# Attention over head groups: transposes two groups back, values three, factors and small work at other places of the cycle

## The chip, the core and the metric

The program runs on one core of a Trainium2 chip. Five engines work side by side: TensorE (PE; matmuls, with weight loads as PEld), VectorE (DVE), ScalarE (ACT), GpSimd (POOL) and SyncE (SP, which starts DMA transfers). Each works through its own list in the order in which the code gives it, and semaphores make one wait for another. TensorE writes to PSUM, the others read it there. The metric is the time of one execution on the device in microseconds; less is better.

## The reference

The input x has 16 sequences of 256 tokens with 128 features. Two layers follow, each with a residual sum. The first is a recurrent layer with gates. The second sends each token to 2 of 8 experts, and each expert is an attention with 16 heads of 8 features over its whole sequence; the two results are weighted by the token's gates.

```python
x = x + xlstm(layernorm(x))      # pre = x@W+b; i, f, o, z; scan over 256 tokens; out / rms(out) * scale
# second layer, with x normalized:
h = relu(layernorm(x @ rW1.T + rb1) * ln_g + ln_b)
probs = softmax(h @ rW2.T + rb2)             # 8 experts
tp, ti = top_k(probs, 2); tp = tp / tp.sum(-1, keepdims=True)
for e in range(8):                            # out = sum over experts
    q, k, v = heads(x @ qW[e].T + qb[e]), heads(x @ kW[e].T + kb[e]), heads(x @ vW[e].T + vb[e])
    p = softmax(q @ k.T / sqrt(8))            # 256 x 256, each of 16 heads
    out += (heads_back(p @ v) @ oW[e].T + ob[e]) * gate[e]
x = x + out
```

## The kernel before

All is in fp32 but for the masks. The 16 heads make 8 groups (p = 0 to 7) of two heads h, so there are 16 x 8 = 128 groups, n = 8b + p. Every group holds all eight experts' features of its two heads: a mask in q keeps the features of each token's expert of rank r (0 or 1), so that one matmul with 64 rows gives the scores of a head. Each group goes through these steps, and a cycle of the main loop does a different step for each of several groups:

- TensorE projects q and k (into PSUM ps_m) and v (ps_v); VectorE adds bias and mask to q (`q_evac`, L614) and evicts v (`v_evac`, L619), ScalarE evicts k (`k_evac`, L361).
- `scores` (L844): 16 matmuls in the trace, into ps_s of rank 0 and of rank 1.
- `maxes` (L625, VectorE): the negative maxima by rank. `exp` (L368, ScalarE): four exponentials by rank with their sums in den.
- `factors` (L633 and L636, VectorE): 1/den times the token's gate, for one rank. `scaled` (L232, GpSimd): prob times the factor, two halves by rank.
- `to_keys` (L856, TensorE): eight transposes by rank, as 4 for each of two halves, into ps_t, which has room for one rank; `to_sbuf` (L374, ScalarE) copies each half to probT.
- `values` (L868, TensorE): probT times v, into ps_v. `masked` (L642, VectorE) multiplies by the mask, `summed` (L242, GpSimd) adds both ranks.
- For a whole sequence `project` (L877 and L883) multiplies the sums of its eight groups by o_w in ps_m, `finished` (L646) adds that to x, and SyncE writes the sequence out.

In cycle n TensorE does the scores of n, the projections of n + 1, the transposes of n - 1 and the values of n - 2; VectorE masks n - 3. ps_v holds in turn the projected v, the values of a group and the small matmuls of other stages; ps_m is shared likewise. So the order matters on each engine, and the code sets it by hand: one `cycle(b, p, q2, q1, q0)` for each engine. Its last three arguments are the later sequences whose small work is put between: routing and masks of b + 1 (q2), gates and scans of the recurrent layer for b + 2 (q1), first normalization of b + 3 (q0). That work is spread over p = 0 to 7: forget and input gates in p = 1, routing's transposes in p = 2, the router's hidden layer in p = 3, logits and first choice (L579 to L585) in p = 4, second choice in p = 5, gates (L593 to L601) in p = 6, masks and the transposed hidden state in p = 7, normalization by rms and residual sum (L222, GpSimd) in p = 0. `project` stands in p = 2 of the next sequence, `output_z` in p = 3. The loop runs b = 1 to 12; sequences 0, 13, 14 and 15 are written out, with the first steps of sequences 0 to 2 ahead and the last groups' steps behind.

prob has four buffers (two groups of two ranks), v_m four, probT four. VectorE does `factors` for rank 0 of group n late in cycle n and for rank 1 of group n - 1 between the two maxima of cycle n. ScalarE does most small work between exponentials of rank 0 and of rank 1.

## Time and profile before

| | |
|---|---|
| median of 3 runs | 1173.4 us (1172.22 to 1174.45) |
| the profiled execution | 1166.48 us |
| its span, first to last instruction | 1164.7 us |
| TensorE busy | 1082.0 us |
| VectorE busy | 954.0 us |
| ScalarE busy | 864.6 us |
| GpSimd busy | 701.3 us |

The page has busy times, the chain that ended last, groups of instructions with their mean time, and DMA. Matmuls are pipelined and their ends are modelled, so a busy TensorE is not one at its peak. The views used below are the list of waits, stretches of time with each engine's busy time in them, and timelines: rows in order of time, where equal instructions are merged (x16), with the idle time before the first of them and what ended it. Engines that are off the path that sets the end may wait at no cost. DMA moves 7.78 MB in all, nearly all of it at the start.

### The profile page before, as it was taken

What the parts mean: (1) busy time and instruction counts of PE and PEld (TensorE: products, weight loads), DVE (VectorE), ACT (ScalarE), POOL (GpSimd) and SP (SyncE); (2) the same over time, 40 slices, a digit from 0 to 9 for tenths busy, and PEclk for the clock granted to TensorE, in tenths of its full rate; (3) what the DMA queues carried; (4) which work ended last, traced back from release to release, by engine and by line L of the source; (5) the groups of instructions that cost most, each with busy time, mean ns of one, the idle gap of its engine ahead of it and who ended that gap; (6) DMA issues with size and microseconds to landing.
All of it is one profiled execution on the core that took longest, in us unless ns stands there. A gap on an engine that the chain in (4) does not pass through costs nothing.

```text
span 1164.7 us, 26297 instructions
## 1 busy us (share of the span) xinstructions
PE 1082.0 (93%) x8144; PEld 817.5 (70%) x8144; DVE 954.0 (82%) x2228; ACT 864.6 (74%) x2949; POOL 701.3 (60%) x784
## 2 busy tenths in 40 slices
PE   3599999999999999999999999999999999999997
PEld 2466767777676776767677677686767767677775
DVE  5898888888789887888888888888888878878653
ACT  2378778687777868778677777867778677777874
POOL 1366666565566756666565566756566565666654
PEclk9999999999999999999999999999999999999999
DMA  5000000000000000000000000000000000000000
GB/s 179 1 1 1 6 1 0 5 0 5 0 5 0 0 5 0 5 0 0 5 0 5 0 5 0 0 5 0 5 0 0 5 1 6 1 6 1 1 6 5
DMA packets 9478, 7.78 MB, mean 7 GB/s; under 512 B 1880, under 2 KB 8160, under 8 KB 9440
## 3 DMA queue, kind: packets, MB, share of 16 engines
q1 hardware_dynamic: 9008, 7.04, 1.8%
q8 instruction: 21, 0.34, 0.1%
q10 hardware_dynamic: 432, 0.26, 0.1%
q14 instruction: 17, 0.14, 0.0%
HBM read 5.20 MB, written 2.10 MB: 6 GB/s over the span
## 4 chain that ended last, share of the span: by engine, by line
PE 64%; DVE 13%; issue 11%; POOL 7%; ACT 5%; DMA 0%; DVEq 0%; POOLq 0%; ACTq 0%
PE ps_v L868 16%; PE ps_s L844 15%; PE ps_t L856 13%; POOL prob L232 5%; PE ps_m L883 5%; ACT prob L368 4%; PE ps_m L827 3%; PE ps_v L833 3%; PE ps_m L828 3%; DVE negmax L625 2%; DVE q_m L614 2%; DVE run_n L496 1%; PE ps_v L774 1%; PE ps_v L803 1%; POOL o_sum L242 1%
## 5 line engine op out<-in xcount | busy, mean ns | idle before, releaser
L232 POOL TENSOR_TENSOR prob<-prob,fac 128x512 f32<-128x512 f32 x512 | 533.0, 1062 | 271.9 <-DVE fac L636 270.0
L368 ACT ACTIVATE prob<-ps_s,negmax 128x256 f32<-128x256 f32 x1024 | 473.2, 485 | 166.0 <-DVE negmax L625 166.0
L625 DVE TENSOR_REDUCE negmax<-ps_s 128x4 f32<-128x1024 f32 x256 | 312.4, 1221 | 26.0 <-PE ps_s L844 21.3
L856 PE MATMUL ps_t<-ident,prob 128*128 128x128 f32 x2048 | 285.5, 277 | 29.1 <-ACT probT L374 24.7
L374 ACT ACTIVATE probT<-ps_t 128x512 f32<-128x512 f32 x512 | 282.7, 618 | 22.2 <-PE ps_t L856 18.7
L856 PEld LDWEIGHTS ps_t<-ident,prob 128*128 128x128 f32 x2048 | 227.3, 141 | 70.1 <-POOL prob L232 45.1
L844 PE MATMUL ps_s<-k_m,q_m 64*128 64x256 f32 x2048 | 262.7, 393 | 6.5 <-ACT prob L368 4.5
L868 PE MATMUL ps_v<-probT,v_m 128*64 128x256 f32 x2048 | 258.2, 396 | 0.9 <-DVE o_m L642 0.8
L844 PEld LDWEIGHTS ps_s<-k_m,q_m 64*128 64x128 f32 x2048 | 183.8, 187 | 84.3 <-ACT prob L368 46.4
L368 ACT ACTIVATION_READ_ACCUMULATOR prob<-ps_s,negmax 128x1 f32 x1024 | 223.8, 219 | 0.0
L868 PEld LDWEIGHTS ps_v<-probT,v_m 128*64 128x64 f32 x2048 | 139.2, 140 | 84.0 <-issue 27.1
L242 POOL TENSOR_TENSOR o_sum<-o_m 128x256 f32<-128x256 f32 x128 | 92.7, 724 | 112.3 <-DVE o_m L642 112.3
L642 DVE TENSOR_TENSOR o_m<-ps_v,mask 128x512 f32<-128x512 f32 x128 | 87.9, 687 | 74.2 <-PE ps_v L868 69.4
L614 DVE SCALAR_TENSOR_TENSOR q_m<-ps_m,q_b,mask 128x512 f32<-128x512 f32 x128 | 95.0, 742 | 1.1 <-PE ps_m L828 1.1
L827 PE MATMUL ps_m<-x_cur,q_w 128*128 128x256 f32 x256 | 83.1, 406 | 0.0
L833 PE MATMUL ps_v<-v_w,x_cur 128*128 128x128 f32 x512 | 78.5, 276 | 0.0
L828 PE MATMUL ps_m<-x_cur,k_w 128*128 128x256 f32 x256 | 76.6, 381 | 0.0
L633 DVE RECIPROCAL fac<-den 128x4 f32<-128x4 f32 x256 | 42.9, 168 | 36.4 <-ACT prob L368 36.2
L213 POOL TENSOR_TENSOR rs<-ve,mhalf 128x2 f32<-128x2 f32 x48 | 33.6, 699 | 60.7 <-DVE ve L463 60.7
L361 ACT ACTIVATE k_m<-ps_m,k_b 128x256 f32<-128x256 f32 x128 | 60.9, 476 | 12.3 <-DVE q_m L614 10.6
L833 PEld LDWEIGHTS ps_v<-v_w,x_cur 128*128 128x128 f32 x512 | 67.9, 193 | 0.2
L883 PE MATMUL ps_m<-o_w,o_sum 128*128 128x128 f32 x512 | 59.8, 275 | 0.0
(102 smaller groups left out, 950.4 us busy)
## 6 DMA issues: line engine op xcount, KB each, us to landing
out<-xs SPq DMA_DIRECT2D x16, 128.0 KB, 1.8
xs<-in_x SPq DMA_DIRECT2D x1, 768.0 KB, 10.1
q_w<-in_qW SPq DMA_DIRECT2D x1, 512.0 KB, 5.8
k_w<-in_kW SPq DMA_DIRECT2D x1, 512.0 KB, 6.6
v_w<-in_vW SPq DMA_DIRECT2D x1, 512.0 KB, 7.4
v_b<-in_vb SPq DMA_DIRECT2D x1, 512.0 KB, 8.2
o_w<-in_oW SPq DMA_DIRECT2D x1, 512.0 KB, 8.8
w_gates<-in_W ACTq DMA_DIRECT2D x1, 256.0 KB, 2.6
```

What stands on the lines that cost most here:

```text
L232: pool.tensor_tensor(pr, pr, bc(fac[:, u * 4 + 2 * h:u * 4 + 2 * h + 2], T), ALU.mult).then_inc(s["scaled_ready"], 1)
L368: act.activation(prob[u][:, c * T:(c + 1) * T], ps_s[r][:, c * T:(c + 1) * T], ACT.Exp, bias=negmax[:, u * 4 + c:u * 4 + c + 1], accum_out ...
L374: act.activation(probT[2 * (p % 2) + r][:, h * 512:(h + 1) * 512], ps_t[h][:, :], ACT.Copy).then_inc(s["pT_ready"], 1)
L614: dve.scalar_tensor_tensor(tile2(q_m[p % 2][:, :]), qp, q_b[:, p:p + 1], tile2(seq(mask, b, 2 * T)), ALU.add, ALU.mult).then_inc(s["q_read ...
L625: dve.tensor_reduce(negmax[:, u * 4:u * 4 + 4], ps_s[r][:, :].rearrange("p (c k) -> p c k", c=4), AX.X, ALU.max, negate=True).then_inc(s[" ...
L827: pe.matmul(ps_m[:, 0:T], q_w[:, p * 128:(p + 1) * 128], x_cur[:, :], start=True, stop=True)
L828: pe.matmul(ps_m[:, T:2 * T], k_w[:, p * 128:(p + 1) * 128], x_cur[:, :], start=True, stop=True).then_inc(s["qk_ps"], 1)
L833: last = pe.matmul(ps_v[:, c * 128:(c + 1) * 128], x_cur[:, c * 128:(c + 1) * 128], v_w[:, p * 128:(p + 1) * 128], start=True, stop=True)
L844: last = pe.matmul(ps_s[r][:, h * 512 + j * T:h * 512 + (j + 1) * T], q_m[p % 2][64 * h:64 * h + 64, r * T + j * 128:r * T + (j + 1) * 128 ...
L856: last = pe.transpose(ps_t[h][:, c * T + j * 128:c * T + (j + 1) * 128], prob[2 * (p % 2) + r][:, h * 512 + j * T + c * 128:h * 512 + j * ...
L868: last = pe.matmul(ps_v[64 * h:64 * h + 64, r * T:(r + 1) * T], v_m[p % 4][:, c * 128 + 64 * h:c * 128 + 64 * h + 64], probT[2 * (p % 2) + ...
L883: last = pe.matmul(ps_m[:, half * 128:(half + 1) * 128], o_sum[:, p * T + half * 128:p * T + (half + 1) * 128], o_w[:, p * D:(p + 1) * D], ...
```

## The change

- TensorE's transposes in cycle n are those of group n - 2, its values those of n - 3; VectorE masks n - 4, GpSimd sums n - 4. prob gets eight buffers and v_m eight, with the factors' tables twice as long.
- `factors` does both ranks of n - 1 with two instructions at the end of VectorE's cycle n, in front of the pieces that the list below leaves behind it. `scaled` does both ranks behind it, at the end of GpSimd's cycle.
- VectorE's small work is placed anew: both choices in p = 4, gates in p = 5, the first normalization's moments in p = 6 and its product in p = 7, the scans in p = 3. The residual sum goes from GpSimd to VectorE (p = 0). Behind the factors stand the moments of x in p = 0, half of the forget gate's reciprocals in p = 2, `finished` in p = 3, and the denominators' reciprocals in p = 5 and 6.
- ScalarE does gates, hidden state and choices behind rank 1's exponentials, two small exponentials ahead of rank 0's.
- TensorE's `output_z` goes from p = 3 to p = 2, `project` from p = 2 to p = 3. The tail gets one more group's transposes and values.

VectorE in p = 4 of the sequence that is written out behind the loop, before (evictions of v for p = 5, then stabilizer, denominators, factors, the logits' eviction and the first choice):

```order
L619 TENSOR_TENSOR v_m<-ps_v,v_b 128x256
L496 SCALAR_TENSOR_TENSOR run_n<-run_m,run_n 128x256
L499 SCALAR_TENSOR_TENSOR dn<-g_o,run_n 128x256
L504 RECIPROCAL rdn<-dn 128x64
L633 RECIPROCAL fac<-den 128x4
L636 TENSOR_TENSOR fac<-fac,gate 128x4
L561 TENSOR_TENSOR lg<-ps_m,rb_bc 128x16
L579 TENSOR_REDUCE best<-lg 128x2
L580 TENSOR_TENSOR eq<-lg,best 128x16
```

The same place in the changed kernel, from the same eviction on:

```order
L620 TENSOR_TENSOR v_m<-ps_v,v_b 128x256
L493 SCALAR_TENSOR_TENSOR run_n<-run_m,run_n 128x256
L562 TENSOR_TENSOR lg<-ps_m,rb_bc 128x16
L580 TENSOR_REDUCE best<-lg 128x2
L581 TENSOR_TENSOR eq<-lg,best 128x16
L582 TENSOR_TENSOR eq<-eq,rev 128x16
L583 TENSOR_REDUCE hit<-eq 128x2
L584 TENSOR_TENSOR goh<-eq,hit 128x2x8
L586 SCALAR_TENSOR_TENSOR lg<-goh,lg 128x16
L580 TENSOR_REDUCE best<-lg 128x2
```

Denominators left this cycle, the second choice came in, and the factors (now 128x8) stand behind both choices.

GpSimd in p = 0 and the start of p = 1 of that sequence, before (root of the mean square, running sum, scaling of rank 1 of the last group, scaling of rank 0 of this one, residual sum):

```order
L213 TENSOR_TENSOR rms<-ms,mhalf 128x2 [waits ms_ready]
L242 TENSOR_TENSOR o_sum<-o_m 128x256 [waits om_ready]
L232 TENSOR_TENSOR prob<-prob,fac 128x512 [waits fac_ready]
L232 TENSOR_TENSOR prob<-prob,fac 128x512
L232 TENSOR_TENSOR prob<-prob,fac 128x512 [waits fac_ready]
L232 TENSOR_TENSOR prob<-prob,fac 128x512
L222 TENSOR_TENSOR xs<-xs,h_tok 128x256 [waits h3_ready]
L242 TENSOR_TENSOR o_sum<-o_m 128x256 [waits om_ready]
```

The same place in the changed kernel:

```order
L213 TENSOR_TENSOR rms<-ms,mhalf 128x2 [waits ms_ready]
L239 TENSOR_TENSOR o_sum<-o_m 128x256 [waits om_ready]
L229 TENSOR_TENSOR prob<-prob,fac 128x512 [waits fac_ready]
L229 TENSOR_TENSOR prob<-prob,fac 128x512 x3
L213 TENSOR_TENSOR rs<-ve,mhalf 128x2 [waits ve2_ready]
L239 TENSOR_TENSOR o_sum<-o_m 128x256 [waits om_ready]
```

The four scalings follow one wait and belong to one group; the residual sum is gone from here, and the root for the second normalization comes behind all four.

The diff, cut to its core:

```diff
-        prob = [sb(f"prob{i}", [128, 1024]) for i in range(4)]
+        prob = [sb(f"prob{i}", [128, 1024]) for i in range(8)]
...
             def scaled(n, p, r):
-                u = 2 * (p % 2) + r
-                pool.wait_ge(s["fac_ready"], 2 * n + r + 1)
+                u = 2 * (p % 4) + r
+                if r == 0:
+                    pool.wait_ge(s["fac_ready"], n + 1)
...
-            def factors(n, p, r, b):
+            def factors(n, p, b):
...
-                dve.wait_ge(s["probs_ready"], 8 * n + 4 * r + 4)
-                dve.reciprocal(f, den[:, i:i + 4]).then_inc(s["rden_ready"], 1)
+                dve.wait_ge(s["probs_ready"], 8 * n + 8)
+                dve.reciprocal(f, den[:, i:i + 8]).then_inc(s["rden_ready"], 1)
...
             def cycle(b, p, q2, q1, q0):
                 n = PAIRS * b + p
-                if exists(n - 3):
-                    masked(n - 3, b if p >= 3 else b - 1)
+                if exists(n - 4):
+                    masked(n - 4, b if p >= 4 else b - 1)
...
-                if exists(n - 1):
-                    to_keys(n - 1, (p - 1) % PAIRS, 0)
+                if exists(n - 2):
+                    to_keys(n - 2, (p - 2) % PAIRS, 0)
...
-                if p == 2 and exists(n - PAIRS):
+                if q1 is not None and p == 2:
+                    output_z(q1)
+                if p == 3 and exists(n - PAIRS):
                     project(b - 1)
-                if q1 is not None and p == 3:
-                    output_z(q1)
...
-                if exists(n - 2):
-                    values(n - 2, (p - 2) % PAIRS, n + 2 if exists(n + 1) else n + 1)
+                if exists(n - 3):
+                    values(n - 3, (p - 3) % PAIRS, n + 2 if exists(n + 1) else n + 1)
```

## Rows read from the trace of the kernel before

**Rows 1.** The page, part 1: busy time, share of the span, instructions by engine.
```profile
PE 1082.0 (93%) x8144; PEld 817.5 (70%) x8144; DVE 954.0 (82%) x2228; ACT 864.6 (74%) x2949; POOL 701.3 (60%) x784
```

**Rows 2.** Waits: engine, line, whom it waited for: total us, times, longest.
```profile
POOL prob L232 <- DVE fac L636: 270.0, 209, 4.3
ACT prob L368 <- DVE negmax L625: 166.0, 86, 5.1
...
PEld ps_t L856 <- POOL prob L232: 45.1, 76, 1.7
```

**Rows 3.** Stretches: us, busy (instructions) by engine, granted clock, DMA share, GB/s.
```profile
502.50:511.69 9.19, 7.47 (x58) 5.47 (x56) 8.65 (x22) 6.13 (x22) 5.43 (x6) 1.00 0.00 0
511.69:520.25 8.56, 7.74 (x60) 5.67 (x58) 6.71 (x18) 6.68 (x23) 5.83 (x7) 1.00 0.00 0
520.25:528.19 7.94, 7.77 (x62) 5.79 (x61) 6.52 (x17) 6.56 (x25) 4.39 (x6) 1.00 0.00 0
528.19:535.99 7.80, 7.64 (x59) 5.38 (x57) 6.52 (x15) 7.07 (x26) 6.01 (x8) 1.00 0.00 0
535.99:544.28 8.29, 8.29 (x64) 6.29 (x62) 7.44 (x18) 6.79 (x23) 7.04 (x9) 1.00 0.00 0
544.28:555.75 11.47, 11.47 (x96) 9.62 (x94) 9.60 (x18) 8.62 (x29) 5.57 (x6) 1.00 0.01 2
555.75:564.26 8.51, 8.51 (x66) 6.57 (x64) 7.54 (x20) 5.14 (x18) 5.48 (x7) 1.00 0.04 12
564.26:571.74 7.48, 7.48 (x61) 5.72 (x59) 7.00 (x16) 6.85 (x25) 4.07 (x6) 1.00 0.00 0
571.74:582.57 10.83, 9.11 (x58) 6.11 (x57) 8.65 (x22) 7.62 (x26) 6.57 (x7) 0.84 0.00 0
1126.58:1133.90 7.32, 7.32 (x59) 5.46 (x57) 4.66 (x9) 6.18 (x22) 4.75 (x6) 1.00 0.01 3
```

**Rows 4.** Timeline, plain group: start, us, engine, line, operation [idle before, releaser].
```profile
1129.47 1.04 PE L856 MATMUL ps_t<-ident,prob 128*128 128x128 f32 x8
...
1130.85 1.24 PE L856 MATMUL ps_t<-ident,prob 128*128 128x128 f32 x8
...
1131.43 0.42 PEld L856 LDWEIGHTS ps_t<-ident,prob 128*128 128x128 f32 x4 [0.20 <-POOL prob L232]
```

**Rows 5.** Timeline of VectorE and GpSimd, p = 4 to 6 of one sequence.
```profile
499.93 0.87 DVE L496 SCALAR_TENSOR_TENSOR run_n<-run_m,run_n 128x256 f32<-128x256 f32 x1
...
504.95 0.69 DVE L642 TENSOR_TENSOR o_m<-ps_v,mask 128x512 f32<-128x512 f32 x1
...
509.13 0.16 DVE L579 TENSOR_REDUCE best<-lg 128x2 f32<-128x16 f32 x1
...
510.33 0.18 DVE L633 RECIPROCAL fac<-den 128x4 f32<-128x4 f32 x1
...
510.79 2.04 POOL L232 TENSOR_TENSOR prob<-prob,fac 128x512 f32<-128x512 f32 x2 [1.61 <-DVE fac L636]
```

**Rows 6.** Timeline of TensorE in the same sequence, p = 4 to 2.
```profile
500.40 0.29 PE L812 MATMUL ps_m<-rw,hr_T 128*128 128x16 f32 x2
...
508.46 1.42 PE L856 MATMUL ps_t<-ident,prob 128*128 128x128 f32 x8 [1.58 <-ACT probT L374]
...
518.03 0.41 PE L774 MATMUL ps_m<-ident,goh 128*128 128x128 f32 x2 [0.82 <-DVE goh L601]
...
528.19 2.41 PE L844 MATMUL ps_s<-k_m,q_m 64*128 64x256 f32 x16
...
548.81 1.12 PE L856 MATMUL ps_t<-ident,prob 128*128 128x128 f32 x8
```

**Rows 7.** Cores: span and mean granted clock.
```profile
core 0: 1164.7 us, clock 0.991
```

**Rows 8.** Timeline of TensorE behind the last group.
```profile
1151.35 0.66 PE L856 MATMUL ps_t<-ident,prob 128*128 128x128 f32 x4 [1.21 <-POOL prob L232]
```

**Rows 9.** The source line of a normalization: count, min/median/max ns, first and last start.
```profile
L535 DVE TENSOR_SCALAR x_n<-xs,mv,rs x32: 341/1054/1077, 24.3 to 1034.2; 128x128 f32 x24, 128x128 f32<-128x128 f32 x8
```

More of the change, by code:

```diff
@@ L392, in cycle @@
                 exp(n, p, 0, 3)
+                for c in range(4):
+                    exp(n, p, 1, c)
                 if q1 is not None and p == 1:
                     forget_input(q1)
-                if q1 is not None and p == 3:
+                if q1 is not None and p == 2:
                     output_z(q1)
-                if q1 is not None and p == 2:
-                    input_exp(q1)
                 if q2 is not None and p == 6:
@@ L402, in cycle @@
                     hidden_tokens(q1)
-                for c in range(4):
-                    exp(n, p, 1, c)
-                if q2 is not None and p == 5:
-                    gate_exp(q2)
-                if exists(n - 1):
-                    to_sbuf(n - 1, (p - 1) % PAIRS, 1, 0)
-                    to_sbuf(n - 1, (p - 1) % PAIRS, 1, 1)
+                if exists(n - 2):
+                    to_sbuf(n - 2, (p - 2) % PAIRS, 1, 0)
+                    to_sbuf(n - 2, (p - 2) % PAIRS, 1, 1)
             normed_t(0)
@@ L439, in _ @@
                 cycle(B - 1, p, None, None, None)
-            for r in range(2):
-                for h in range(2):
-                    to_sbuf(LAST, PAIRS - 1, r, h)
+            for n in (LAST - 1, LAST):
+                for r in range(2):
+                    for h in range(2):
+                        to_sbuf(n, n % PAIRS, r, h)
         @block.vector
@@ L667, in cycle @@
                     v_evac(n + 1, (p + 1) % PAIRS)
-                if q1 is not None and p == 0:
-                    normed_in(q1)
+                if q2 is not None and p == 0:
+                    residual(q2)
                 if q2 is not None and p == 1:
-                    moments_mid(q2)
+                    normed_mid(q2)
                 if q1 is not None and p == 2:
@@ L717, in _ @@
             scans(0)
+            stabilized(0)
             denominators(0)
@@ L724, in _ @@
             mean_square(0)
-            hidden_scaled(0)
+            residual(0)
             moments_mid(0)
@@ L760, in _ @@
                 cycle(B - 1, p, None, None, None)
+            masked(LAST - 3, B - 1)
+            factors(LAST, PAIRS - 1, B - 1)
             masked(LAST - 2, B - 1)
-            factors(LAST, PAIRS - 1, 1, B - 1)
             masked(LAST - 1, B - 1)
```

153 lines of the change are left out of this document (83 added, 70 removed).

## The prediction

> **What bounds the kernel now.** I read the engines' busy line first: TensorE 93%, VectorE 82%, ScalarE 74%, GpSimd 60% [rows 1]. TensorE is nearly full, so only its waits can be won. The list of waits comes second: GpSimd's scaling waits 270 us for VectorE's factors, and TensorE's weight loads of the transposes wait 45.1 us for that scaling [rows 2]. The chain is factors (VectorE), scaling (GpSimd), transpose (TensorE), all inside one cycle of a head group. Third, one sequence of eight head groups, cut where each group's scores begin [rows 3]. The rows are groups p = 5, 6, 7, 0, 1, 2, 3, 4, then p = 5 again: 9.19, 8.56, 7.94, 7.80, 8.29, 11.47, 8.51 and 7.48 us, 69.24 for the eight. The reader is to see that p = 1 to 4 have TensorE busy throughout, and that p = 5 to 0 have not.
>
> Fourth, a group of the last sequence, which has no small work of other stages: 7.32 us, the last row of [rows 3]. Its second eight transposes take 1.24 us where the first eight take 1.04, and the weight load between them waits 0.20 for scaling [rows 4]. That row is what the chain costs even where nothing is late. Fifth, p = 5: TensorE stands 1.58 us before the second transposes, and p = 6: 0.82 us before the transposes of the choices [rows 6]. Both start on VectorE in p = 4: its list of small operations ends so late that the next masked product begins at 504.95, 2.45 us after that group's scores began at 502.50 [rows 5, 3].
>
> **The change part by part.**
>
> *Transposes two back, values three.* No operation is added to TensorE, except that the last groups' work goes into the tail. In a group's cycle its transposes now want scaling that VectorE's factors released one cycle earlier. The 0.20 of the plain group goes: 7.32 - 0.20 = 7.12. What is late next there is ScalarE's copy of the first transposes, which ended about 0.1 us before the scaling did; so I take 0.20, with bounds 0.10 and 0.20. In p = 2 the second eight take 1.12 against 1.04 [rows 6] (p = 3 and 4 alike, p = 1 is 0.06 longer), so I take 0.14, 0.08, 0.08, 0.08 there. Projection moves from p = 2 to p = 3 and the output gate from p = 3 to p = 2: only the sum of the two counts. So p = 1: 8.15; p = 2 and 3: 19.98 - 0.16 = 19.82; p = 4: 7.40.
>
> *Factors of both ranks at the cycle's end.* Two instructions go where four stood, and none stands between the two maxima any more: some 0.4 us of VectorE. Scaling becomes 4 x 1.02 = 4.08 us in one piece (two took 2.04), released some 0.46 us after the factors begin (510.33 to 510.79 [rows 5]). It is wanted from 3.0 us into the next cycle's scores until 4.7 (first to last transpose [rows 4]). If factors begin at time F of a cycle of length P, the last quarter is ready at F + 0.46 + 4.08 - P, so there is no wait as long as F is under P + 0.2.
>
> *VectorE's cycle.* Masked product, two maxima, query and value evictions end at about 4.9 us (499.93 is 4.91 after that group's scores [rows 5]). The worst cycle is p = 4. Stabilizing is one operation, 0.46 here since GpSimd stands idle (0.87 in the row, beside the input product): 5.4. The logits' matmul began at 500.40, 5.38 into its group [rows 6], and lasts 0.29, so the logits' eviction starts at 5.5 to 5.7 and ends near 5.7. Choosing twice: six operations took 1.20 where GpSimd stood idle (509.13 to 510.33 [rows 5]); in the new order scaling is over by then, so two times 1.20 gives F = 8.1, against P = 7.40. That is 0.7 past the end, 0.5 past the limit. Scaling ends at 8.1 + 0.46 + 4.08 - 7.40 = 5.24 of p = 5, and the second transposes' last half starts at 5.3 instead of 4.7: p = 5 becomes 7.12 + 0.6 = 7.7. Bounds: 7.12 if logits come sooner, 9.0 if two operations of the choice meet GpSimd and take 0.7 more each, as the normalization does (0.34 and 1.05 [rows 9]).
>
> In the other cycles VectorE's extra work ahead of the factors (0.4 to 3 us) ends within P, and long or slow pieces (two moments, reciprocals) stand behind the factors. Gates move to p = 5, so the choices are ready when p = 6 wants them: 8.56 - 0.82 - 0.21 = 7.53. p = 7 loses the 0.08 of transposes and the 0.17 of a late key eviction (a row at 525.94, not shown): 7.69. The residual sum goes from GpSimd (0.72) to VectorE (about 0.42, as other 128x256 sums there); VectorE pays it inside p = 0, where it ends 0.4 late at the worst, and each cycle begins with 0.5 us in which VectorE waits for the scores.
>
> *ScalarE's small work behind rank 1's exponentials.* Up to 0.8 us per cycle moves behind the last exponential. In p = 0 of before, scores took 2.41 [rows 6] instead of 2.00, since the exponentials stood behind the copies of the hidden state; with 0.26 more in the transposes p = 0 becomes 7.80 - 0.67 = 7.13. What is queued behind the small work is the second pair of transposed copies, wanted 3 us into the next group; ScalarE waited 86 times, 166.0 us in all, for the maxima ahead of a group's exponentials [rows 2], about 1.07 in a plain cycle, which covers it. In p = 7 that cover is used up to 0.3 us; if it fails, it costs that much once a sequence.
>
> *New waits.* VectorE's final sum waits in p = 3 for the projection, which ends about 1.8 us before the group does; only the next masked product is queued behind it: nothing. GpSimd's wait for the value projection in p = 6 stands ahead of the running sum, the copy of the tokens, a root and the scaling; it is met at about 4.4 us and factors come at 6.5: nothing.
>
> **The sum.** 7.7 + 7.53 + 7.69 + 7.13 + 8.15 + 19.82 + 7.40 = 65.4 against 69.24: 3.8 us a sequence. Sequences 1 to 13 give 49. Sequence 0 has the same p = 5 to 7: 2.8. Sequence 14 has only a part of the small work; I take 3.4, bounds 2 and 4.5. The last has seven plain cycles, 1.4. The ends: the tail gets eight more transposes twice and one more set of values, 2 x 0.87 + 1.88 = 3.6, but fills the 1.21 us that TensorE waited there [rows 8]; the first cycles have that much less to do, though ScalarE bounds them. I take a loss of 0.7, bounds -1 and +4. Together 49 + 2.8 + 3.4 + 1.4 - 0.7 = 56.
>
> The clock is the other term. The second p = 5 took 10.83 us at a granted clock of 0.84, the first 9.19 at 1.00: 1.64 us for one fall to the lower of the two levels (1.2 of 2.4 GHz) [rows 3]. Over the run 0.991 is granted, so 0.009 x 1164.7 = 10.5 us are missing, which is six such falls of 0.16 x 10.83 = 1.7 [rows 7]. What went ahead of that one is the stop of 1.58 us in p = 5. With that stop cut to pieces of 0.6 and less I take it that they go: 6 x 1.64 = 9.8. Bounds 0 and 9.8. The same stop stands in the first p = 5 without a fall [rows 6], so the rows alone don't settle it.
>
> The Trainium skill (TensorE: Matmul & The Clock Gate, Part 1: The HAM clock gate) says that the throttled clock is the default, that activity releases it and idleness brings it back. By that rule all falls would go; the row of the first p = 5, with the same idle time at a clock of 1.00, shows that idleness there was not enough by itself.
>
> 56 + 9.8 = 66. The profiled execution took 1166.48 us (span 1164.7), 6.9 under the median of 1173.4; the difference carried over to the median gives 1173.4 - 66 = 1107.
>
> **The rivals.** *The falls stay* (they come from the run of load, not from the stop): 1107 + 10 = 1117. For it: equal stops with and without a fall. Against: all lies on p = 5.
>
> *A new wait takes half.* The maxima wait for a late VectorE, and ScalarE's first copies behind them hold the second transposes. VectorE starts p = 5 0.7 to 1 us late in my walk; if the same happens in four cycles of a sequence at 0.5 us each, 14 x 2 = 28 us come back: 1135. For it: VectorE is 82% busy over all, and 59 of 65 us a sequence would be 91%. Against: operations that met GpSimd get shorter (below).
>
> *Slower: VectorE and GpSimd block each other, in a circle.* The normalization of 128x128 takes 0.34 us at least but 1.05 in the median [rows 9], since scaling runs beside it. If late factors put the 4.08 us of scaling onto the next cycle's small operations, these take 0.7 us more each, and the next factors come later still. It decides from 66 / 14 = 4.7 us a sequence; seven operations at 0.7 in p = 4 to 0 would do (4.9), and with ten, 7 us, it gives 1107 + 14 x 7 = 1205. Against: in my walk scaling ends by 5.3 at the worst and mostly by 4, and small work starts at 4.9.
>
> The Trainium skill (SBUF — State Buffer, section SBUF: two separate sides) has a rule for this: VectorE and GpSimd share one pair of ports as an exclusive lock, and the loser blocks for the whole instruction. By it the circle is possible wherever the two meet; the median of 1.05 beside scaling of 1.02 agrees.
>
> *Not what it says:* if the copies and not the scaling hold the plain group, 0.1 of its 0.2 stays in each of 128 cycles: 13 us, inside the range.
>
> **How the numbers follow.** Forecast 0.62, falls stay 0.14, half taken 0.18, slower 0.04, no change 0.02. The range reaches from 1093 (p = 5 at 7.12 gives 8 us, sequence 14 and the ends the rest) to 1137 (half taken, with 2 us). Faster by over 0.2% (about what a measurement here can tell from no change): 0.94; same 0.02; slower 0.04.
>
> **What would show it.** The stretch of p = 5 at 7.7 with waits of at most 0.6; a plain group at 7.12 with no wait for scaling; p = 0 with scores of 2.0; the normalization near 0.34; granted clock 0.999 or so. Wrong would be a list of waits led, for TensorE, by ScalarE's copies or by scaling with over 1 us in several groups of a sequence, or VectorE's small operations still at 1.05.

## The result: 1111.3 us, ratio 0.948

| | before | after |
|---|---|---|
| median | 1172.8 us (4 runs, 1167.37 to 1174.45) | 1111.3 us (4 runs, 1110.22 to 1112.35) |
| ratio, 95% interval | | 0.9483 (0.9451 to 0.9515) |
| the profiled execution | 1166.48 us | 1110.22 us |
| its span | 1164.7 us | 1108.4 us |

The page of the changed kernel, part 1 (busy time, share, instructions by engine), answers to [rows 1]:

```profile
PE 1061.9 (96%) x8144; PEld 818.3 (74%) x8144; DVE 838.1 (76%) x1988; ACT 855.2 (77%) x2949; POOL 676.3 (61%) x768
```

TensorE's busy time fell by 20 us with the same work: six falls of the clock are gone (9.8 us), and rows that held a wait are shorter; the second transposes of p = 6, for one, went from 1.25 us to 1.11. VectorE's fell by 116 us. Its factors went from 89.5 us in 512 instructions to 46.2 in 256, and 16 residual sums came in with 6.8 us; the rest are operations that got shorter.

The list of waits (engine, line, whom it waited for: total us, times, longest), for [rows 2]:

```profile
POOL prob L229 <- DVE fac L638: 307.2, 113, 6.7
...
ACT prob L364 <- DVE negmax L626: 87.9, 83, 5.0
...
PEld ps_t L865 <- POOL prob L229: 12.3, 34, 1.1
...
PE ps_t L865 <- ACT probT L370: 5.7, 17, 1.1
```

TensorE's wait for scaling went from 45.1 us to 12.3, ScalarE's for the maxima from 166.0 to 87.9. GpSimd waits longer, for factors that come once a cycle.

Stretches, for [rows 3] (us, busy time and instructions of PE, PEld, DVE, ACT and POOL, granted clock, DMA share, GB/s), one sequence from p = 6 to p = 5, then a plain group:

```profile
486.26:493.67 7.41, 7.41 (x60) 5.68 (x58) 6.59 (x17) 6.10 (x22) 6.32 (x8) 1.00 0.00 0
493.67:501.44 7.77, 7.77 (x63) 5.80 (x61) 6.19 (x13) 6.70 (x24) 5.32 (x7) 1.00 0.00 0
501.44:508.99 7.55, 7.30 (x58) 5.46 (x57) 6.85 (x17) 6.77 (x27) 5.04 (x6) 1.00 0.00 0
508.99:517.23 8.24, 8.24 (x64) 6.30 (x63) 5.04 (x10) 7.32 (x27) 6.70 (x9) 1.00 0.00 0
517.23:525.47 8.24, 8.24 (x64) 6.30 (x63) 6.40 (x12) 7.18 (x26) 4.18 (x5) 1.00 0.00 0
525.47:537.14 11.67, 11.67 (x99) 9.99 (x97) 7.74 (x21) 7.83 (x26) 7.04 (x9) 1.00 0.01 3
537.14:544.53 7.39, 7.39 (x61) 5.80 (x59) 5.95 (x15) 4.98 (x19) 2.47 (x4) 1.00 0.05 14
544.53:552.40 7.87, 7.61 (x59) 5.45 (x57) 7.37 (x23) 6.32 (x24) 5.11 (x6) 1.00 0.00 0
1027.63:1034.83 7.20, 7.20 (x59) 5.44 (x57) 4.41 (x7) 6.42 (x24) 4.92 (x6) 1.00 0.01 2
```

The eight sum to 66.14 us against 69.24. TensorE is busy throughout but for p = 0 and p = 5 (0.25 and 0.26 us). No stretch of the loop has a lower clock, where before had six falls; the view of the cores, for [rows 7]:

```profile
core 0: 1108.4 us, clock 1.000
```

Two source lines of VectorE, the normalization (L535 in [rows 9]) and the mean square (count, min/median/max ns, first and last start):

```profile
L536 DVE TENSOR_SCALAR x_n<-xs,mv,rs x32: 336/341/346, 24.3 to 976.4; 128x128 f32 x24, 128x128 f32<-128x128 f32 x8
...
L517 DVE TENSOR_SCALAR ms<-ssq x16: 167/840/843, 20.3 to 965.2; 128x2 f32<-128x2 f32 x16
```

The normalization went from 1054 ns to 341 in the median. The mean square, an operation on 128x2, went the other way, to 840 at a minimum of 167.

### The profile page after: what moved, and what is told of

It reads as the page before. It is cut to its first block, busy times and chain, and to the rows that moved or that the text cites. A ratio compares the mean times of both kernels' runs of the same rounds, so it can differ in the third digit from the quotient of the medians.

```text
span 1108.4 us, 25850 instructions
## 1 busy us (share of the span) xinstructions
PE 1061.9 (96%) x8144; PEld 818.3 (74%) x8144; DVE 838.1 (76%) x1988; ACT 855.2 (77%) x2949; POOL 676.3 (61%) x768
## 4 chain that ended last, share of the span: by engine, by line
PE 71%; DVE 10%; ACT 7%; issue 6%; POOL 5%; DMA 0%; DVEq 0%; ACTq 0%; POOLq 0%
PE ps_v L877 17%; PE ps_t L865 17%; PE ps_s L853 16%; PE ps_m L892 5%; POOL prob L229 5%; ACT prob L364 4%; PE ps_m L836 4%; DVE negmax L626 3%; PE ps_v L842 3%; PE ps_m L837 3%; DVE q_m L615 1%; PE ps_v L783 1%; ACT probT L370 1%; PE ps_v L812 1%; ACT sq L331 1%
## 5 line engine op out<-in xcount | busy, mean ns | idle before, releaser
L229 POOL TENSOR_TENSOR prob<-prob,fac 128x512 f32<-128x512 f32 x512 | 516.1, 1039 | 307.3 <-DVE fac L638 307.2
L364 ACT ACTIVATE prob<-ps_s,negmax 128x256 f32<-128x256 f32 x1024 | 472.4, 495 | 87.9 <-DVE negmax L626 87.9
L626 DVE TENSOR_REDUCE negmax<-ps_s 128x4 f32<-128x1024 f32 x256 | 304.0, 1218 | 36.0 <-PE ps_s L853 36.0
L865 PE MATMUL ps_t<-ident,prob 128*128 128x128 f32 x2048 | 280.4, 277 | 10.0 <-ACT probT L370 5.7
L865 PEld LDWEIGHTS ps_t<-ident,prob 128*128 128x128 f32 x2048 | 226.8, 141 | 48.2 <-POOL prob L229 12.3
L853 PE MATMUL ps_s<-k_m,q_m 64*128 64x256 f32 x2048 | 258.0, 391 | 3.6 <-ACT prob L364 3.6
L877 PE MATMUL ps_v<-probT,v_m 128*64 128x256 f32 x2048 | 249.3, 385 | 0.8 <-DVE o_m L644 0.8
L853 PEld LDWEIGHTS ps_s<-k_m,q_m 64*128 64x128 f32 x2048 | 188.1, 187 | 70.9 <-ACT prob L364 35.1
L364 ACT ACTIVATION_READ_ACCUMULATOR prob<-ps_s,negmax 128x1 f32 x1024 | 233.7, 228 | 0.0
L213 POOL TENSOR_TENSOR rs<-ve,mhalf 128x2 f32<-128x2 f32 x48 | 37.5, 781 | 81.4 <-DVE ve L460 81.4
L620 DVE TENSOR_TENSOR v_m<-ps_v,v_b 128x256 f32<-128x256 f32 x128 | 53.9, 421 | 23.1 <-PE ps_v L842 23.1
L341 ACT ACTIVATE hr_T<-ps_v 128x128 f32<-128x128 f32 x16 | 4.4, 277 | 72.1 <-PE ps_v L817 72.1
```

Of the source, the lines that this page charges most:

```text
L229: pool.tensor_tensor(pr, pr, bc(fac[:, u * 4 + 2 * h:u * 4 + 2 * h + 2], T), ALU.mult).then_inc(s["scaled_ready"], 1)
L364: act.activation(prob[u][:, c * T:(c + 1) * T], ps_s[r][:, c * T:(c + 1) * T], ACT.Exp, bias=negmax[:, u * 4 + c:u * 4 + c + 1], accum_out ...
L626: dve.tensor_reduce(negmax[:, u * 4:u * 4 + 4], ps_s[r][:, :].rearrange("p (c k) -> p c k", c=4), AX.X, ALU.max, negate=True).then_inc(s[" ...
L853: last = pe.matmul(ps_s[r][:, h * 512 + j * T:h * 512 + (j + 1) * T], q_m[p % 2][64 * h:64 * h + 64, r * T + j * 128:r * T + (j + 1) * 128 ...
L865: last = pe.transpose(ps_t[h][:, c * T + j * 128:c * T + (j + 1) * 128], prob[2 * (p % 4) + r][:, h * 512 + j * T + c * 128:h * 512 + j * ...
L877: last = pe.matmul(ps_v[64 * h:64 * h + 64, r * T:(r + 1) * T], v_m[p][:, c * 128 + 64 * h:c * 128 + 64 * h + 64], probT[2 * (p % 2) + r][ ...
```

## The experiments

After the result I held **theory A**, the first part of the prediction: factors, scaling and transposes inside one cycle make the stops, and a cycle of slack takes them away. **Theory B** was the rival: the places on VectorE make them, since its small operations are held up by GpSimd's scaling and pile up in p = 4, and the skew gives little. The changes were taken apart for that: the skew alone, the places alone, both without the joined factors. The groups' lengths in a sequence of the loop without a fall of the clock, from where each group's scores begin, in us:

| kernel | p=5 | 6 | 7 | 0 | 1 | 2+3 | 4 | sum | median of runs |
|---|---|---|---|---|---|---|---|---|---|
| before | 9.19 | 8.56 | 7.94 | 7.80 | 8.29 | 19.98 | 7.48 | 69.24 | 1170.5 to 1172.8 |
| ScalarE's part alone | 9.21 | 8.55 | 7.94 | 7.80 | 8.30 | 19.90 | 7.46 | 69.16 | 1168.2 |
| p = 4 lighter, alone | 8.51 | 8.90 | 7.94 | 7.79 | 8.30 | 19.98 | 7.47 | 68.89 | 1153.9 |
| skew alone | 8.97 | 8.56 | 7.94 | 7.61 | 8.24 | 20.24 | 7.39 | 68.95 | 1156.3 |
| places alone | 8.52 | 7.54 | 7.94 | 7.45 | 8.29 | 19.91 | 7.45 | 67.10 | 1125.1 |
| skew and places, factors by rank | 7.63 | 7.77 | 7.94 | 7.20 | 8.24 | 19.90 | 7.39 | 66.07 | 1109.8 |
| after | 7.87 | 7.41 | 7.77 | 7.55 | 8.24 | 19.91 | 7.39 | 66.14 | 1111.1 to 1111.3 |
| after, ScalarE's part undone | 7.86 | 7.42 | 7.81 | 7.61 | 8.24 | 20.07 | 7.39 | 66.40 | 1117.9 |
| after, factors first in p = 4 | 9.88 | 7.42 | 7.76 | 7.56 | 8.24 | 19.91 | 7.39 | 68.15 | 1147.2 |
| after, mean square later | 7.87 | 7.42 | 7.76 | 7.20 | 8.24 | 19.90 | 7.39 | 65.78 | 1107.4 |
| after, logits early | 7.30 | 7.42 | 7.76 | 7.56 | 8.24 | 19.91 | 7.43 | 65.62 | 1103.5 |
| after, both of these | 7.30 | 7.42 | 7.76 | 7.20 | 8.24 | 19.90 | 7.44 | 65.26 | 1098.8 |

### The skew alone

```diff
-                if exists(n - 1):
-                    to_keys(n - 1, (p - 1) % PAIRS, 0)
+                if exists(n - 2):
+                    to_keys(n - 2, (p - 2) % PAIRS, 0)
...
-                    values(n - 2, (p - 2) % PAIRS, n + 2 if exists(n + 1) else n + 1)
+                    values(n - 3, (p - 3) % PAIRS, n + 2 if exists(n + 1) else n + 1)
```

> The kernel before with the skew alone: transposes of group n-2, values of n-3, masked products and sums of n-4, eight buffers of prob and of v_m; factors stay by rank at their old places, and so does VectorE's and ScalarE's small work (the projection has to go to p = 3 and the output gate to p = 2 with it). Theory A (the chain of factors, scaling and transposes within one cycle was the loss, and a cycle of slack takes it away wherever VectorE's work stands): p = 5 from 9.19 us to about 7.8, p = 6 from 8.56 to about 8.3 (gates still stand late in p = 6, so the choices' transposes still wait), a plain group from 7.32 to 7.2, in all 14 x 2.3 us and the clock's falls: about 1125 us, range 1115 to 1135. Theory B (the places are what counts: VectorE's small operations meet GpSimd's scaling and take three times as long, and this makes the stops): the skew alone takes only the 0.1 of each group, 128 x 0.12 = 15 us: about 1158, range 1150 to 1165.

Measured: 1156.3 us, ratio 0.9871 (0.9837 to 0.9904), inside what theory B had said, though not by B's sum of 0.12 us in each group. p = 5 is still 8.97. Its timeline (start, us, engine, line, operation, idle before and releaser), from the last scaling that its second transposes want:

```profile
497.20 1.04 POOL L232 TENSOR_TENSOR prob<-prob,fac 128x512 f32<-128x512 f32 x1
...
503.37 0.69 DVE L644 TENSOR_TENSOR o_m<-ps_v,mask 128x512 f32<-128x512 f32 x1
503.98 1.22 DVE L627 TENSOR_REDUCE negmax<-ps_s 128x4 f32<-128x1024 f32 x1
...
505.23 0.47 ACT L369 ACTIVATE prob<-ps_s,negmax 128x256 f32<-128x256 f32 x1 [3.04 <-DVE negmax L627]
...
506.88 1.11 PE L859 MATMUL ps_t<-ident,prob 128*128 128x128 f32 x8 [1.67 <-ACT probT L375]
```

The group's scores began at 500.83, so VectorE came 2.54 us late, about as in [rows 5]; ScalarE stood 3.04 us before the exponentials, and its copies of the first transposes are queued behind two of them. So the second transposes stop for 1.67 us, though their scaling was over at 498.24. In the kernel before, two paths end at this stop. TensorE's row names ScalarE's copy for the 1.58 us [rows 6]; the row of its weight load names scaling:

```profile
507.14 2.04 POOL L232 TENSOR_TENSOR prob<-prob,fac 128x512 f32<-128x512 f32 x2 [0.69 <-DVE fac L636]
508.43 0.42 PEld L856 LDWEIGHTS ps_t<-ident,prob 128*128 128x128 f32 x4 [1.75 <-POOL prob L232]
509.23 0.42 PEld L856 LDWEIGHTS ps_t<-ident,prob 128*128 128x128 f32 x4 [0.37 <-POOL prob L232]
```

The first of these two scalings ended at 508.16, 0.27 us before the load, so the copy came last, but not by much; the second load did wait for scaling. (The load's row in the skew alone names scaling too, for 1.83 us, though that was long over: the times decide here, not the names.) Both paths begin at the same late VectorE: its maxima hold ScalarE, and its factors, which stand between those maxima, hold GpSimd. The skew takes away the second path alone. What makes VectorE late in p = 4 of the kernel before are in the main two operations of the first choice, beside scaling:

```profile
502.48 0.82 DVE L580 TENSOR_TENSOR eq<-lg,best 128x16 f32<-128x16 f32 x1
503.33 0.96 DVE L581 TENSOR_TENSOR eq<-eq,rev 128x16 f32<-128x16 f32 x1
```

With GpSimd idle, in the second choice, they take 0.17 each; so they are 1.44 of the 2.45 us. With the skew alone they took 0.83 and 0.96, and the other slow operations stay too:

```profile
L537 DVE TENSOR_SCALAR x_n<-xs,mv,rs x32: 340/1056/1078, 24.4 to 1023.8; 128x128 f32 x24, 128x128 f32<-128x128 f32 x8
```

Theory A falls: in the loop the skew is worth 69.24 - 68.95 = 0.29 us a sequence, 4 us in all (p = 2 and 3 lost 0.26, the others won 0.55). Most of the rest of its gain are the falls of the clock, which are gone from the loop (below).

### The places alone

```diff
-                if exists(n - 2):
-                    to_keys(n - 2, (p - 2) % PAIRS, 0)
+                if exists(n - 1):
+                    to_keys(n - 1, (p - 1) % PAIRS, 0)
...
-                    factors(n - 1, (p - 1) % PAIRS, b if p >= 1 else b - 1)
+                factors(n, p, 0, b)
...
-                if p == 3 and exists(n - PAIRS):
+                if p == 2 and exists(n - PAIRS):
                     finished(b - 1)
```

(against after; rank 1's factors stand between the two maxima again, and ScalarE's part keeps its new places)

> The changed kernel without the skew: transposes of n-1, values of n-2, masked products of n-3, projection and output gate in p = 2 and p = 3 as before; factors by rank (rank 0 at the end of VectorE's cycle n, rank 1 of n-1 between the maxima of cycle n); VectorE's and ScalarE's small work at the new places. Theory A: the chain is still inside one cycle, and with both choices ahead of the factors of p = 4 these begin at about 8.2 us, so scaling of rank 1 ends near 5.6 us of p = 5 and the second transposes there wait about 1.5 us as before; only p = 6 gets its 0.8 us and p = 0 its 0.4: about 1160 us, range 1150 to 1180. Theory B: small operations are off the scaling, each 0.2 to 0.7 us shorter, and the stops go with them: about 1130, range 1120 to 1140.

Measured: 1125.1 us, ratio 0.9624 (0.9584 to 0.9663): 45 us, inside theory B's range and 35 us from A's number. Of these, 2.14 us a sequence are some 28 us; the falls of the clock are gone from this loop too. p = 6 lost 1.02 us, p = 5 0.67, p = 0 0.35. The normalization:

```profile
L532 DVE TENSOR_SCALAR x_n<-xs,mv,rs x32: 336/340/347, 24.2 to 992.5; 128x128 f32 x24, 128x128 f32<-128x128 f32 x8
```

So it is the order on VectorE, not the skew, that took the operation out of scaling's way. Which of the moved pieces carries how much was not taken apart. What is left in p = 5 is theory A's wait, now visible:

```profile
558.92 0.66 PE L860 MATMUL ps_t<-ident,prob 128*128 128x128 f32 x4 [0.58 <-POOL prob L228]
559.92 0.66 PE L860 MATMUL ps_t<-ident,prob 128*128 128x128 f32 x4 [0.34 <-POOL prob L228]
```

Theory A's wait is there, but as the second in line: once VectorE is no longer late it costs 0.9 us, and the skew takes these 0.9 away (p = 5 at 8.52 and 7.63 in the table).

### Skew and places, factors by rank

```diff
-                    factors(n - 1, (p - 1) % PAIRS, b if p >= 1 else b - 1)
+                factors(n, p, 0, b)
...
                 maxes(n, p, 0)
+                if exists(n - 1):
+                    factors(n - 1, (p - 1) % PAIRS, 1, b if p >= 1 else b - 1)
```

> The changed kernel with the factors by rank again: rank 0 of group n at the end of VectorE's cycle n, rank 1 of n-1 between the two maxima of cycle n, scaling in two pieces as before; skew and all other places as changed. Theory A: with a cycle of slack it is of no moment when in the cycle the factors come; two instructions more and a scaling that runs beside the small operations again cost VectorE some 1 us a cycle, which is seen only in p = 4, 5 and 0: 1111 to 1118 us. Theory C (the joined factors are what frees VectorE from GpSimd: with the scaling of rank 0 and rank 1 spread over the cycle the small operations meet it again and p = 4 to 0 grow by 0.5 us each): about 1140.

Measured: 1109.8 us, ratio 0.9482 (0.9453 to 0.9511), the changed kernel's own. Joining the factors moves time between groups (p = 5 and 0 longer by 0.24 and 0.35, p = 6 and 7 shorter by 0.36 and 0.17) and is worth nothing by itself; theory C, by which the joined factors free VectorE, falls. The time is a little under theory A's range, too. With this the parts can be set against each other: skew alone 0.29 us a sequence, places alone 2.14, both 3.17. The skew is worth 1.03 behind the places and 0.29 without them.

### One move on the kernel before

```diff
-                if q1 is not None and p == 4:
-                    denominators(q1)
-                    denominator_chunk(q1, 0)
                 if q2 is not None and p == 5:
                     choose(1, q2)
+                if q1 is not None and p == 5:
+                    denominators(q1)
...
                 if q1 is not None and p == 5:
+                    denominator_chunk(q1, 0)
                     denominator_chunk(q1, 1)
```

> The kernel before with one move on VectorE: stabilizer, denominators and their first reciprocal go from p = 4 to p = 5 (the first two behind the second choice, the reciprocal behind the factors). No skew, no other place changed. Theory B (the stop in p = 5 comes from a VectorE that begins p = 5 2.45 us late, by way of the maxima and ScalarE's copies): without 1.8 us of work VectorE begins p = 5 about 1.1 us late, logits come at 500.7 on the trace's scale of before, p = 5 falls from 9.19 to about 7.9 us; with the load in p = 5, p = 6 may grow by 0.2. 1.1 to 1.3 us a sequence, 16 us, and the falls of the clock (10 us and more) go with the stop: 1140 to 1150. Theory A (factors, scaling and transposes inside one cycle make the stop): factors of rank 1 come early in p = 5 as before, only by the lateness of VectorE; with denominators now ahead of rank 0's factors in p = 5 the chain gets longer by 1.4 us there, and p = 6 takes what p = 5 gives: 1165 to 1172.

Measured: 1153.9 us, ratio 0.9849 (0.9821 to 0.9878), between the two. p = 5 fell to 8.51, not 7.9, and p = 6 grew by 0.34:

```profile
497.83 0.18 DVE L633 RECIPROCAL fac<-den 128x4 f32<-128x4 f32 x1 [1.08 <-ACT prob L368]
...
501.01 0.69 DVE L642 TENSOR_TENSOR o_m<-ps_v,mask 128x512 f32<-128x512 f32 x1
...
504.51 1.43 PE L856 MATMUL ps_t<-ident,prob 128*128 128x128 f32 x8 [0.90 <-ACT probT L374]
```

VectorE then waited 1.08 us for ScalarE's sums ahead of the factors, with logits and choice queued behind; two operations of the choice were held beside scaling as before (0.83 and 0.96). So it came 1.78 us late in p = 5, not 1.1. TensorE's stop followed it, from 1.58 to 0.90 with the same releaser. That VectorE's lateness sets the stop holds; what one operation weighs in its list depends on the wait behind which it stood. In the loop this is 0.35 us a sequence; most of the rest of the 18 us is the clock, which has no fall left in the loop.

### Factors ahead of the choices in p = 4

```diff
+                if p == 4:
+                    factors(n - 1, p - 1, b)
                 if q2 is not None and p == 4:
                     logits(q2)
                     choose(0, q2)
                     choose(1, q2)
...
-                if exists(n - 1):
+                if exists(n - 1) and p != 4:
                     factors(n - 1, (p - 1) % PAIRS, b if p >= 1 else b - 1)
```

> The changed kernel with one move: in p = 4 the factors stand ahead of the logits and the two choices, so that the four scalings (4.03 us on GpSimd) run beside these twelve small operations. The order of all other work, and the sum of work, are as changed. Theory B (VectorE and GpSimd lock each other out, a small operation waits until a scaling of 1.03 us has ended): two to four of the choices' operations take 0.8 to 1.0 us in place of 0.17, VectorE ends p = 4 about 1.5 to 2.5 us later than 545.68, p = 5 goes from 7.87 to 9.4 to 10.2 us: 1130 to 1145, and the falls of the clock may come back. Rival (no such lock, the long operations of the kernel before were long for another reason): scaling is ready earlier, p = 5 is no longer than before, 1108 to 1111.

Measured: 1147.2 us (1144.24 to 1150.11), against 1111: theory B's range passed by 2 us. Two instructions moved ahead cost 36 us. The timeline of VectorE, GpSimd and TensorE:

```profile
560.71 4.03 POOL L229 TENSOR_TENSOR prob<-prob,fac 128x512 f32<-128x512 f32 x4 [2.91 <-DVE fac L638]
...
561.12 0.66 DVE L581 TENSOR_TENSOR eq<-lg,best 128x16 f32<-128x16 f32 x1
561.81 0.96 DVE L582 TENSOR_TENSOR eq<-eq,rev 128x16 f32<-128x16 f32 x1
562.81 0.17 DVE L583 TENSOR_REDUCE hit<-eq 128x2 f32<-128x16 f32 x1
563.01 0.76 DVE L584 TENSOR_TENSOR goh<-eq,hit 128x16 f32<-128x16 f32 x1
563.81 0.96 DVE L586 SCALAR_TENSOR_TENSOR lg<-goh,lg 128x16 f32<-128x16 f32 x1
...
569.42 1.11 PE L867 MATMUL ps_t<-ident,prob 128*128 128x128 f32 x8 [2.05 <-ACT probT L370]
```

Four scalings run back to back from 560.71, some 1.0 us each. Four operations of 0.17 to 0.18 us took 0.66, 0.96, 0.76 and 0.96, each ending where a scaling ends; the reduction between them kept its 0.17 within the third scaling. The 2.7 us so lost appear as a VectorE that starts p = 5 3.45 us after the scores (in the changed kernel 1.15), and as a stop of 2.05 us behind ScalarE's copy. The sequence grew by 2.01 us, 28 of the 36 us; the rest are falls of the clock, back in five of the groups p = 5 (granted 0.990 over the profiled execution).

### ScalarE's part

Undone in the changed kernel:

```diff
-                for c in range(4):
-                    exp(n, p, 1, c)
                 if q1 is not None and p == 1:
                     forget_input(q1)
...
                 if q1 is not None and p == 7:
                     hidden_tokens(q1)
+                for c in range(4):
+                    exp(n, p, 1, c)
```

> The changed kernel with ScalarE's small work (forget and input gates in p = 1, output gate in p = 2, choices in p = 6, hidden state in p = 7) between rank 0's and rank 1's exponentials again, as in the kernel before. Theory A (rank 1's exponentials are late by this work, and the next group's scores wait for them): p = 7 grows by about 0.4 us, p = 1, 2 and 6 by 0.1 each, as the scores of p = 0 took 2.41 instead of 2.00 us before: 1111 + 14 x 0.6 = 1119 us. Rival (the copies that now stand behind the small work wait as long as the exponentials would): 1109 to 1112.

Measured: 1117.9 us (1117.29 to 1118.6), 6.7 above the changed kernel: 0.26 us a sequence (0.16 in p = 2 and 3, 0.06 in p = 0, 0.04 in p = 7), 3.4 us over the loop; most of the rest lies ahead of the loop, where the first sequence took 64.0 us for 59.8 (60.9 in the second profile of the changed kernel). And alone, on the kernel before:

```diff
+                for c in range(4):
+                    exp(n, p, 1, c)
                 if q1 is not None and p == 1:
                     forget_input(q1)
...
                 if q1 is not None and p == 7:
                     hidden_tokens(q1)
-                for c in range(4):
-                    exp(n, p, 1, c)
```

> The kernel before with ScalarE's small work (gates, hidden state, choices) behind rank 1's exponentials, nothing else. In the changed kernel this part was worth 0.27 us a sequence in the stretches and 6.7 us of the whole. If the parts add, the kernel before gains as much: 1165 to 1167 from 1171.5. Rival (behind VectorE's lateness the copies pay what the exponentials gain): 1170 to 1174.

Measured: 1168.2 us, ratio 0.9971 (0.9956 to 0.9986), between the two. The sequence is 0.08 shorter. p = 0 is where I had looked for 0.41:

```profile
530.36 2.00 PE L844 MATMUL ps_s<-k_m,q_m 64*128 64x256 f32 x16
...
535.69 0.66 PE L856 MATMUL ps_t<-ident,prob 128*128 128x128 f32 x4 [0.34 <-POOL prob L232]
```

The scores took 2.00 as forecast, against 2.41 [rows 6], and the group kept its 7.80: the time went to the next wait, for scaling.

### The two stops left, and a faster kernel

The mean square of p = 0, moved:

```diff
-                if q2 is not None and p == 0:
-                    mean_square(q2)
                 maxes(n, p, 0)
...
                 maxes(n, p, 1)
+                if q2 is not None and p == 0:
+                    mean_square(q2)
```

> The changed kernel with one move on VectorE: in p = 0 the mean square (a 128x2 operation that takes 0.84 us there, with GpSimd's scaling beside it) stands behind the second maxima and not ahead of the first. Theory A (the 0.84 in place of about 0.2 makes the maxima late, ScalarE's exponentials and copies behind them, and so TensorE's second transposes): p = 0 from 7.55 to about 7.2 us, 13 x 0.35 = 4.6 us: 1106 to 1107. Rival (the mean square is late then, so its root and the residual behind it, and the wait moves into VectorE's later part of p = 0 and to p = 1): 1111 or above.

Measured: 1107.4 us (1105.93 to 1109.99). The changed kernel once more, to compare with:

> The changed kernel once more, as the mark for the three runs beside it: 1110 to 1112.5 us, sequences of 66.14 us.

That gave 1111.1 us (1110.46 to 1113.48), sequences of 66.13. In the changed kernel p = 0 reads so:

```profile
500.20 4.03 POOL L229 TENSOR_TENSOR prob<-prob,fac 128x512 f32<-128x512 f32 x4 [2.45 <-DVE fac L638]
502.42 0.84 DVE L517 TENSOR_SCALAR ms<-ssq 128x2 f32<-128x2 f32 x1
503.18 2.34 DVE L626 TENSOR_REDUCE negmax<-ps_s 128x4 f32<-128x1024 f32 x2
...
506.07 1.11 PE L865 MATMUL ps_t<-ident,prob 128*128 128x128 f32 x8 [0.25 <-ACT probT L370]
```

The 0.84 us end where the third of the four scalings ends, at 503.2. With the move VectorE does it in 0.16, behind the maxima:

```profile
503.11 0.16 DVE L517 TENSOR_SCALAR ms<-ssq 128x2 f32<-128x2 f32 x1
```

p = 0 is 7.20, a plain group's length. Next, the logits:

```diff
-                pe.matmul(ps_m[:, 0:2 * NE], hr_T[:, :], rw2[:, :], start=True, stop=True).then_inc(s["lg_ps"], 1)
+                pe.matmul(ps_v[:, 256:256 + 2 * NE], hr_T[:, :], rw2[:, :], start=True, stop=True).then_inc(s["lg_ps"], 1)
...
                     qk_proj((p + 1) % PAIRS)
+                if q2 is not None and p == 4:
+                    logits(q2)
```

(with VectorE's eviction of the logits right behind the second maxima, and the projection of v behind that eviction)

> The changed kernel with the logits 0.5 to 0.6 us earlier in p = 4: their matmul goes into the free half of ps_v right behind the projections of q and k, and VectorE evicts them behind the second maxima, so that it no longer waits 0.39 us for them ahead of the choices. If p = 5 is long (7.87 us against 7.20 of a plain group) because VectorE ends p = 4 0.8 to 1.1 us late and starts the next maxima so late, p = 5 falls to about 7.3 us and the sum to 1111 - 14 x 0.5 = 1104 (1103 to 1106). If p = 5 is long since scaling stands on VectorE's operations in p = 5 itself, or since the choices are too long by themselves, it stays at 7.8 and the time at 1111; TensorE may lose 0.2 us in p = 4 by waiting for that eviction ahead of the projection of v.

Measured: 1103.5 us (1103.1 to 1104.49); p = 5 from 7.87 to 7.30, p = 4 0.04 longer. Earlier logits bring factors and maxima forward together, so this run does not tell late scaling from late maxima. Both:

> Both moves, mean square and logits. The two stops lie in different cycles, so the gains should add: p = 0 7.2 and p = 5 7.3 us, sequences of 65.2 us, 1111 - 14 x 0.9 = 1099 (1097 to 1102). If one late VectorE feeds the other, less: 1104.

Measured: 1098.8 us (1098.1 to 1101.45), ratio to before 0.9381 (0.936 to 0.9403). The gains add, 0.36 and 0.52 us a sequence to 0.88. This kernel beats both; its p = 5 and p = 0 now have TensorE busy throughout, too:

```profile
476.85:484.15 7.30, 7.30 (x58) 5.46 (x57) 6.69 (x19) 6.37 (x24) 4.72 (x5) 1.00 0.00 0
499.33:506.53 7.20, 7.20 (x58) 5.47 (x56) 6.23 (x16) 6.88 (x27) 4.82 (x6) 1.00 0.00 0
```

### The clock

```diff
+                if p == 5 and exists(n - 2):
+                    pe.wait_ge(s["fac_ready"], n)
                 if exists(n - 2):
                     to_keys(n - 2, (p - 2) % PAIRS, 1)
```

> The changed kernel with a stop put in: in p = 5 TensorE waits ahead of the second transposes for the factors of that cycle, some 3 us. The stop itself is priced at 14 x 3 = 42 us, beside its relief of p = 5's own wait of 0.6: about 1145 at a clock of 1.00. If a stop of that length ahead of the transposes is what makes the clock fall (the kernel before has falls in p = 5, and six of them 9.8 us), the granted clock is 0.99 or less and the time 10 to 25 us longer: 1155 to 1170. If the fall needs more than one long stop (the skew alone kept a stop of 1.67 us in each p = 5 and had no fall in the loop), the clock stays at 0.997 to 1.00 and the time at 1145.

Measured: 1189.4 us (1186.18 to 1193.69), clock 0.957 to 0.964. The stop and its stretch:

```profile
516.57 1.94 PE L865 MATMUL ps_t<-ident,prob 128*128 128x128 f32 x8 [3.12 <-DVE fac L638]
```

```profile
508.94:522.05 13.11, 9.99 (x58) 6.84 (x56) 7.36 (x23) 7.75 (x26) 8.76 (x9) 0.76 0.00 0
```

Nearly every p = 5 of the loop is 13.1 us long. The eight transposes behind the stop took 1.94 us where 1.12 is usual, at a granted clock of 0.76 over the stretch: TensorE ran at the lower of its two levels for a part of it. A fall here cost 9.99 - 7.61 = 2.4 us of busy time, more than the 1.64 of before, so both expectations were too low. So a stop that was put in does bring the fall. But the runs don't order by its length: stops of 1.58 us (with one of 0.82 in p = 6) had a fall in six of the sequences in the profiled execution of before, 1.60 (and 0.82) in every second one with ScalarE's part alone, 1.67 (and 0.95) none in the skew alone, 2.05 in five of fifteen with factors first, 3.12 in nearly all, 0.90 (and 0.82) none. Stops of one length, at one place, with and without a fall show that the length alone does not decide it; what else does is open. The rule of the Trainium skill that the prediction quoted (TensorE: Matmul & The Clock Gate, Part 1: The HAM clock gate), that idleness brings the lower clock back, agrees with the longest stop; the shorter ones, with and without a fall, it does not sort.

## Why the prediction was right, and where it was not

**The time.** 1107 forecast, 1111.3 measured, inside 1093 to 1137. Two errors of sizes hide behind that. The sum said 66 us on the profiled execution; the spans differ by 1164.7 - 1108.4 = 56.3. And the last step carried the 6.9 us by which before's median stood over its profiled execution to the changed kernel, whose median stands only 1.1 over: of the runs of before on record, those granted 0.991, as the profiled one, took 1166.7 to 1169.1 us, those granted 0.981 to 0.988 took 1169.8 to 1174.3; what the clock took from these goes too. The two errors, 9.7 and 5.8 us, pull opposite ways, so that the forecast came out within 5 us is in part luck.

**The sum.** Forecast 3.8 us a sequence, measured 69.24 - 66.14 = 3.10; 13 x 0.7 = 9.1 of the missing 9.7 us. By terms: p = 0 7.55 for 7.13; p = 5 7.87 for 7.7; p = 1 8.24 for 8.15; p = 2 and 3 19.91 for 19.82; p = 7 7.77 for 7.69; p = 4 7.39 for 7.40; p = 6 7.41 for 7.53.

- *p = 0*, the term that failed. The walk through VectorE priced the residual sum but left the mean square at its old size. Scaling, now in one piece behind the factors, reaches some 2.8 us into the next cycle, and the mean square meets it there: 840 ns for 169 before, in the median. The run with that operation moved gave back 0.35 of the 0.42.
- *p = 5*, right in kind, and 0.17 short. Factors began at 8.22 of p = 4 (forecast 8.1), the last scaling ended at 5.35 of p = 5 (forecast 5.24), and the last weight load of the second transposes came at 5.40, behind 0.36 us for scaling (it was to start at 5.3):

```profile
549.16 0.42 PEld L865 LDWEIGHTS ps_t<-ident,prob 128*128 128x128 f32 x4 [0.30 <-POOL prob L229]
549.93 0.42 PEld L865 LDWEIGHTS ps_t<-ident,prob 128*128 128x128 f32 x4 [0.36 <-POOL prob L229]
```

  The first of the two came 0.29 us after its scaling had ended, so ScalarE's copy may have held that one. The other 0.08 are those of the plain group.
- *The plain group*: 7.32 to 7.20, not 7.12. Its second eight transposes still take 1.12 us for the 1.04 of the first, and their weight loads wait for nothing now:

```profile
1031.87 0.92 PEld L865 LDWEIGHTS ps_t<-ident,prob 128*128 128x128 f32 x8
1031.90 1.12 PE L865 MATMUL ps_t<-ident,prob 128*128 128x128 f32 x8
```

  So the term of 0.20 was too large by 0.08; that ScalarE's copy keeps it, the reason which the prediction gave for its bound of 0.10, is not shown. It is the 0.08 to 0.09 of p = 1, of p = 2 and 3 and of p = 7.
- *The clock*: 9.8 us of falls forecast to go, and all six went. The reason given, the stop of 1.58 us, is not settled: the skew alone kept such a stop and lost the falls. That all six went is right in size and unexplained.
- *The ends*: forecast a loss of 0.7, measured 0.2. p = 4 of the first sequence begins 2.7 us earlier (73.86 for 76.58), the tail from the last group's scores takes 2.9 more (26.4 for 23.5). Its rows, for [rows 8]:

```profile
1086.13 1.12 PE L865 MATMUL ps_t<-ident,prob 128*128 128x128 f32 x8 [1.07 <-ACT probT L370]
...
1099.39 1.95 PE L877 MATMUL ps_v<-probT,v_m 128*64 128x256 f32 x16 [0.79 <-DVE o_m L644]
```

**The mechanism.** The prediction began with the chain of factors, scaling and transposes inside a cycle, and put the stop of p = 5 on VectorE's list in p = 4. The second is what the runs show. In the first, one step failed: "there is no wait as long as F is under P + 0.2" lets the second transposes wait for scaling alone. With the skew alone their scaling was over 8 us before, and TensorE still stood 1.67 us, for ScalarE's copy behind VectorE's late maxima. The row of [rows 6] names that copy; the prediction has the path only among its rivals. Places alone gave 45 us (2.14 a sequence), the skew alone 14 (0.29), both with the falls of the clock in them. The forecast came out because it priced the two together.

**ScalarE's part** was priced at 0.41 in p = 0. It is worth 0.26 a sequence in the changed kernel, 0.20 of it elsewhere, and 0.08 in the kernel before, where the next wait took it.

**The rivals.** The circle of VectorE and GpSimd (4 in 100) didn't come, but its price was right: four held operations lost 2.7 us, 0.66 each for the 0.7 assumed, and one wrong place in p = 4 cost 36 us. The Trainium skill (SBUF — State Buffer, section SBUF: two separate sides) has the pair of ports locked for a whole instruction, for VectorE's operations with two SBUF inputs or in a two-port mode. The rows agree: sums and products of two tiles in SBUF ended with a scaling, a reduction of one tile was not held. The mean square, with one tile, was held too; that it falls under the second kind no run shows. The half-taken gain, by maxima and ScalarE's copies, is the path that was seen in p = 0, at 0.25 us of idle TensorE, and not in four groups at 0.5.
